# Soft-rope attention on TensorE: a part's transposed scores ahead of its weighted sums

**Trace summary.** The page is one execution under the profiler, slowest core; times in us unless marked ns, Lnnn a source line. Parts: engine busy times, 40 slices in busy tenths (PEclk is TensorE's granted clock), DMA queues, the critical chain, the costliest instruction groups (busy, mean ns, idle before and its releaser), DMA issues. The chain is left out here.

```text
span 1269.9 us, 33188 instructions
## 1 busy us (share of the span) xinstructions
PE 1161.6 (91%) x13643; PEld 600.8 (47%) x13643; DVE 913.7 (72%) x1503; ACT 678.3 (53%) x1076; POOL 553.4 (44%) x637
## 2 busy tenths in 40 slices
PE   5467999999999998998999999999999999999987
PEld 3223333333333333335556555655565556555554
DVE  7999797979786666756677667767766686677535
ACT  4325757666665554644455445544554565555443
POOL 2055446363635310456544554454446435544400
PEclk8677999999999999999899999999999999999999
DMA  2532436262524343005101220122022112202210
GB/s 64 122 98 40 100 61 131 41 138 47 118 58 92 92 122 94 18 1 133 49 26 32 56 55 18 40 56 56 13 52 64 40 34 56 56 12 54 56 27 17
DMA packets 60913, 77.51 MB, mean 61 GB/s; under 512 B 9010, under 2 KB 46684, under 8 KB 59740
## 3 DMA queue, kind: packets, MB, share of 16 engines
q1 hardware_dynamic: 59932, 74.61, 24.6%
q10 hardware_dynamic: 832, 0.79, 0.4%
HBM read 40.28 MB, written 19.92 MB: 47 GB/s over the span
## 5 line engine op out<-in xcount | busy, mean ns | idle before, releaser
L1899 POOL TENSOR_TENSOR b_W<-b_W,b_rot 128x512 f32<-128x512 f32 x128 | 160.6, 1274 | 261.4 <-DVE b_rot L1798 261.4
L603 DVE TENSOR_REDUCE a_mN<-ps 128x2 f32<-128x256 f32 (+3 forms) x256 | 202.5, 817 | 52.6 <-PE ps L399 52.2
L761 ACT ACTIVATE a_E<-ps 128x768 f32<-128x768 f32 (+1 forms) x192 | 168.8, 879 | 133.2 <-PE ps L425 130.4
L439 PE MATMUL ps<-a_E,a_v 128*36 128x512 f32 (+3 forms) x1024 | 178.0, 447 | 15.6 <-DVE a_Ot L623 8.7
L1260 PE MATMUL ps<-b_w_qkv,b_hT 128*128 128x512 f32 x384 | 184.7, 612 | 1.1 <-DVE b_v L1735 0.8
L1797 DVE TENSOR_TENSOR b_W<-ps,b_tab 128x512 f32<-128x512 f32 x128 | 87.9, 687 | 111.4 <-ACT b_sq L1556 111.2
L1546 ACT ACTIVATE b_E<-ps 128x512 f32<-128x512 f32 x128 | 69.4, 594 | 153.7 <-PE ps L1227 153.6
L1853 POOL TENSOR_TENSOR b_W<-b_W,b_rn 128x512 f32<-128x512 f32 x128 | 129.9, 1042 | 1.9
L393 PE MATMUL ps<-a_k,a_q 48*64 48x128 bf16 (+3 forms) x1024 | 78.9, 308 | 25.4 <-DMA a_k<-split_rows 15.9
L1260 PEld LDWEIGHTS ps<-b_w_qkv,b_hT 128*128 128x128 f32 x384 | 66.8, 189 | 73.2 <-issue 72.7
L439 PEld LDWEIGHTS ps<-a_E,a_v 128*36 128x36 f32 x1024 | 45.6, 112 | 113.5 <-issue 63.8
(11 more groups left out here) (250 smaller groups left out, 2354.7 us busy)
## 6 DMA issues: line engine op xcount, KB each, us to landing
a_Pq<-kept_probs SPq DMA_DIRECT2D x128, 72.0 KB
b_v_even<-b_v SPq DMA_DIRECT2D x16, 520.0 KB, 5.2
b_v_even<-b_v SPq DMA_DIRECT2D x16, 390.0 KB, 6.4
split_rows<-a_s SPq DMA_DIRECT2D x16, 384.0 KB, 2.8
a_q<-split_rows SPq DMA_DIRECT2D x32, 192.0 KB, 4.6
a_k<-split_rows SPq DMA_DIRECT2D x28, 192.0 KB, 5.4
split_rows<-a_s SPq DMA_DIRECT2D x16, 256.0 KB, 2.1
b_xT<-xs SPq DMA_DIRECT2D x16, 256.0 KB, 3.0
```

Of the source, the lines that this page charges most:

```text
L439: last = pe.matmul(ps[64 * e:64 * e + NODES * AUG, PV, P * j:SEQ], v2[:, j, at:at + NODES * AUG], E[g % 2][:, e, E_OFF[j]:E_OFF[j] + E_COL ...
L603: dve.tensor_reduce(mN[G_ % 2][:, i, 2 * pp:2 * pp + 2], ps[:, first:first + 2, off:off + P * i + P], AX_X, ALU.max).then_inc(S["max_sb"], 1)
L761: act.activation(E[g % 2][:, :, CHUNK_OFF[c]:CHUNK_OFF[c] + n], ps[:, S0:S0 + 2, 0:n], ACT.Exp, scale=SCALE_A).then_inc(S["E_sb"], 1)
L1899: pool.tensor_tensor(w, w, r, ALU.add).then_inc(S["add_sb"], 1)
```

**Timings so far.**

| | before |
|---|---|
| median of 3 runs | 1272.43 us (1270.94 to 1274.25) |
| profiled execution | 1271.69 us, span 1269.9 us |
| PE busy | 1161.6 us, 91% of the span |
| DVE busy | 913.7 us, 72% |
| ACT busy | 678.3 us, 53% |
| POOL busy | 553.4 us, 44% |
| transposed scores, L419 | 92.0 to 550.6 us, 1024 matmuls |
| weighted sums, L439 | 98.8 to 556.2 us, 1024 matmuls |

**Computes.**

```python
node_probs = softmax(x @ Wr)                       # 4 nodes a head
q_r, k_r = rope(q, cos_w, sin_w), rope(k, cos_w, sin_w)
node_w = einsum('bhik,bhjk->bhij', node_probs, node_probs)
scores = einsum('bhid,bhjd->bhij', q_r, k_r) * SCALE + log(node_w + 1e-08)
scores = where(causal, scores, -inf)
attn = softmax(scores, axis=-1)
out = einsum('bhij,bhjd->bhid', attn, v)
```

**Patch.** In the loop of TensorE's program the last third of transposed scores of a part is issued before the third of the weighted sums, not after it. Waits and all other engines' programs stay as they are. In the part that has two thirds of scores, the first stood ahead of the sums already, so the two now follow each other but for the bank's work.

```diff
--- before.py
+++ after.py
@@ -581,10 +581,10 @@
             if G_ is not None:
                 turn_maxima(G_)
             through_bank(r, part)
+            for s, c in now[-1:]:
+                scores(s, c)
             if v is not None:
                 weighted(v, part)
-            for s, c in now[-1:]:
-                scores(s, c)
             yield
 
     def vector(dve):
```

**Outcome.** Slower: a run takes 1.5% more time than it did.

The changed kernel took 1291.38 us (1289.59 to 1292.06, 4 runs) against 1272.34 us: ratio 1.0146, 95% interval 1.0133 to 1.0159, so 19 us slower.

The account below looks back on a forecast made before the run. The prediction took TensorE to set the time in the soft-rope stage, with few idle waits. It summed 1272.4 + 8.4 + 3 - 4 to 1280 us, range 1271 to 1288.

Parts of the forecast that it names:

- the direction: Whole kernel: predicted slower with chance 0.66, within 0.3% 0.20, faster 0.14.
- the steady rounds hardly move: Soft-rope stage: no instruction added or removed, same pieces between two thirds of scores, so steady rounds stay nearly unchanged.
- its own terms: Soft-rope stage: +8.4 us for the maxima's DMA, +3 us for sine rounds, -4 us for exponentials and products.
- The 8.4 us for the maxima's DMA: First scores of a group: wait bared by moving ahead of sums, about 1.05 us in 8 places, +8.4 us.
- The +3 us in the rounds with sines: Once a batch, ScalarE away with sines: exposed wait up to 0.8 us, partly given back; +3 us over eight batches.
- the -4 us elsewhere: Scores waiting for exponentials, sums for VectorE's product: better covered by the new order, 4 of 16 us taken back.
- the scores with the 0.19 us wait: Sine rounds: sums of 0.85 us at 313.05 cover a wait showing only 0.19 us; exposed, it costs up to 0.8.

**Why the direction was right and the size too small.**

**The main cause was not in the forecast.** The change puts full-height weighted sums between the quarter-array scores of one part and the quarter-array maxima of the next. Both are runs of matmuls on 64-row, 64-column quarters of the array. Work on all 128 rows that follows such a block begins 0.16 us after the block's last row of matmuls began; another quarter block begins 0.03 us after it. Over whole blocks the difference is 0.15 us. The change adds 16 of these handovers to a batch in the steady middle of the stage (24 to 40) and 93 in all (205 to 298), by 0.15 each 14 of the 19.7 us. Measured directly, the time from each quarter-array matmul to the next matmul rose by 16.5 us (130.7 to 147.2), that of all other matmuls by 0.6 and the waits by 2.5 (49.3 to 51.8). The proof without any reordering: 128 small full-height matmuls added between scores and maxima gave 1287.7 us, the same 128 behind the maxima 1274.4 us, against 1272.3 us with none.

The Trainium skill, "TensorEngine Tiling (Array Packing)", Key Properties, says that a change of tiling mode drains TensorE. The trace agrees that each such change costs time: 0.16 against 0.03 us on leaving the quarter blocks, and 0.13 against 0.04 us on leaving an added 64-column matmul on the whole array. That TensorE drains there no row shows; what the rows show is that the weights of the new shape begin to load only with their own matmul, where inside a quarter block they load 0.16 us ahead.

**The step that failed** is the sentence that the steady rounds hardly move, since the change adds no instruction and the same pieces lie between two thirds of scores. A steady batch of eight rounds went from 57.9 to 60.3 us. The forecast added up pieces and waits and took the seams between pieces as free. Both kinds of seam stood in the trace of the kernel before, scores to maxima 0.03 us apart and maxima to products 0.16 us. That the direction came out right is owed mostly to this cost, which the forecast didn't have: its own terms, all of them waits and worth +7.4 us together, measured +2.5 us. So the direction was in good part luck.

**The 8.4 us for the maxima's DMA did not come.** The row maxima of four pairs are turned on TensorE, copied by ScalarE and sent by DMA, and the first scores of a group of four wait for them. The forecast held that the first scores of a group, moved ahead of 1.06 us of sums, would bare the wait for the DMA by that much in 8 places. Over the stage the waits for it rose from 5.1 to 7.5 us in 8 places, 2.4 us and not 8.4. In a steady batch they went from 0.56 to 0.65 us only; the rest came in the last batches. With the old order put back at all group starts the kernel took 1290.1 us, 1.3 us less than the whole change. The DMA was not bound to the turn of the maxima on TensorE alone: ScalarE's copy between them began 0.86 us after the turn before (323.62 to 324.48), behind an exponential, and 0.42 us after it now (334.08 to 334.50), as that exponential now begins 1.84 us before the turn, and began 0.04 us before it. From turn to scores it was 5.30 us (323.62 to 328.92) and is 4.64 us (334.08 to 338.72). So 0.66 us of the 1.06 went there, and added handovers filled part of the rest.

ScalarE's timeline after and before at that place:

```profile
332.24 1.01 ACT L761 ACTIVATE a_E<-ps 128x1024 f32<-128x1024 f32 x1
334.50 0.59 ACT L769 ACTIVATE a_mT<-ps 16x512 bf16<-16x512 bf16 x1 [1.25 <-PE ps L457]
```

```profile
323.58 1.00 ACT L761 ACTIVATE a_E<-ps 128x1024 f32<-128x1024 f32 x1
324.48 0.57 ACT L769 ACTIVATE a_mT<-ps 16x512 bf16<-16x512 bf16 x1
```

**The +3 us in the rounds with sines and the -4 us elsewhere.** The forecast put 3 us more on waits for exponentials in the rounds in which ScalarE computes sines, and took 4 us back from the waits for exponentials and for VectorE's products. The two nearly cancel, and in a steady batch they did: waits for exponentials rose from 1.25 to 1.68 us a steady batch, which is 3.4 us over eight, VectorE's split of the maxima became a wait (0.53 us), and GpSimd's values, waited for 0.98 us a batch before, were ready in time. In sum the waits moved by 0.03 us a steady batch. Over the stage the sums' wait for VectorE's product fell from 8.7 to 4.5 us, and that for exponentials rose from 14.8 to 19.2. The place was not quite the one named: the scores with the 0.19 us wait show none after, and the two thirds that now follow each other in the next round wait 1.13 us.

**What the order does to slack.** With the 128 added matmuls between scores and maxima the waits were 1.1 us a batch shorter than with them behind the maxima; in the changed kernel the added handovers shortened nothing (3.29 and 3.32 us), as the waits that the sums used to cover grew at the same time. That this kept the whole cost of the handovers in the time is an inference from the two pairs; no run isolates it. About 3 of the 19.7 us stay open: 2.5 in the quarter blocks beyond 0.15 us a handover and 0.6 in the other matmuls.

**What to carry to other kernels.**

Order work on TensorE so that blocks of matmuls on quarters of the array stand next to each other, and count the places where one shape of matmul is followed by another; with a timeline at hand, read start to start across each kind of seam before costing a reorder as free. When two pieces are swapped in some parts only, look at what meets where the two orders join: with the swap in 7 parts of 24 alone, two thirds of scores met with little between them, and the kernel took 1298.6 us, more than the 1291.4 with the swap everywhere. With the swap in all but the 16 group starts it took 1290.1 us, so a mixed order isn't bad as such. An earlier issue on one engine also lets another's queue run in another order, so a latency read from the trace holds only while that order does.

**What the hardware showed that was not expected.**

- A change of shape costs in both directions. From a quarter block to work on 128 rows it is 0.16 us from the last row's start, against 0.03 us to another quarter block. From a 64-column matmul on the whole array it is 0.13 us to a quarter block or to work on 32 columns, against 0.04 us to another matmul on the whole array.
- The weight loads tell the two kinds of seam apart. Ahead of the sums that follow a quarter block the load begins with the matmul (312.88 us); inside the block it begins 0.16 us ahead (312.56 to 312.72).
- It is not the number format: a bf16 filler between bf16 blocks pays the 0.16 us as well.
- 128 added full-height matmuls at places where a handover stands anyway cost 2.1 us in all, though TensorE's busy time rose by 11.8 us (1161.6 to 1173.4): its waits in the stage fell from 49.3 to 38.8 us. Busy time gained or lost is not time gained or lost, even on the engine that is busy 91% of the span.
